# An adaLN block with a routed FFN: a new order of the first loads, later Q/K units, and one later row scaling

### Which function is being tuned?

```
silu(c) @ wmod -> sa, ca, ga, sb, cb, gb      # six vectors of 1024; |ga|, |gb| at least 0.25
h = layernorm(x) * (1 + ca) + sa
x = x + ga * causal_attention(h)              # 16 heads of 64, D = 1024, S = 2048
h = layernorm(x) * (1 + cb) + sb
x = x + gb * (shared_swiglu(h) + routed_swiglu(h))   # 8 experts, top 1, I = 2048
```

### Which lines change?

The first loads are issued in another order: x tiles 0 to 3 one by one among the wmod tiles, the others and wv after them, wv behind the thirteenth product with a semaphore for each quarter, the tiles of the third vector (wm) behind the eighth normalization, and the second wqk block at the ninth tile of the loop. The diagonal tiles move from VectorE to ScalarE, and tile 0's statistics and normalization go in between the last wmod tiles. Only units 0 to 3 are computed in the loop; every head pair then computes its own units 4 to 7 and the next one's 0 to 3, and VectorE's order follows. The rows of expert 2 are scaled behind the products of expert 1 instead of before them. Two loads of the shared expert's weights move to step 24 of the last head pair.

```diff
@@ sync: first loads
                 e.dma_start(il_h.ap().rearrange("(p b) w -> p (b w)", p=128),
                             il0_h.ap()).then_inc(d_il0, 16)
+                e.wait_ge(a_nx, 8)
                 load_wm(16)
                 load_wm(17)
@@ tensor
                 def project_v(t):
-                    if t == 0:
-                        e.wait_ge(ld_wv, 64)
                     e.wait_ge(a_T, t + 1)
...
                     for dc in range(DC):
+                        if t == 0 and dc % 2 == 0:
+                            e.wait_ge(ld_wv[dc // 2], 16)
...
                     if t:
                         project_v(t - 1)
-                    if t and t % 4 == 0:
-                        unit(2 * (t // 4 - 1))
-                        unit(2 * (t // 4 - 1) + 1)
+                    if t in (4, 8):
+                        unit(t // 2 - 2)
+                        unit(t // 2 - 1)
                 project_v(NB - 1)
-                unit(6)
-                unit(7)
...
-                nu = 8
+                nu = 4
@@ scalar
-                e.wait_ge(v_mod, 6)
-                for t in range(4):
-                    load_x(t)
-                e.wait_ge(p_bc, DC)
-                e.copy(sa_bc[:], S2[0][:]).then_inc(a_bc, 1)
-                for t in range(4, NXT):
-                    load_x(t)
...
+                for n in range(2 * DC):
+                    e.wait_ge(v_mod, n + 1)
...
+                    if n >= 2:
+                        e.wait_ge(p_bc, n - 1)
+                    e.activation(diag[n % 2][:], identb[:], AF.Identity,
+                                 scale=modc[:, n:n + 1]).then_inc(a_dg, 1)
+                    if n in (5, 7, 10, 11):
+                        load_x((5, 7, 10, 11).index(n))
+                    if n == 10:
+                        e.wait_ge(p_bc, DC)
+                        e.copy(sa_bc[:], S2[0][:]).then_inc(a_bc, 1)
+                    if n == 13:
+                        spread_of(0)
+                        normal(0, xt[0][:])
+                for t in range(4, NXT):
+                    load_x(t)
...
                 for t in range(NB):
-                    spread_of(t)
-                    normal(t, xt[t % NXT][:])
+                    if t:
+                        spread_of(t)
+                        normal(t, xt[t % NXT][:])
@@ vector: front
                 for n in range(2 * DC):
                     modulate(n)
-                    if n == 0:
-                        e.wait_ge(d_id, 16)
-                    if n >= 2:
-                        e.wait_ge(p_bc, n - 1)
-                    e.wait_ge(v_mod, n + 1)
-                    e.tensor_scalar_mul(diag[n % 2][:], identb[:],
-                                        modc[:, n:n + 1]).then_inc(v_dg, 1)
+                    if n == 11:
+                        e.wait_ge(ld_x[0], 16)
+                        stats(0, xt[0])
...
-                    if t in (6, 10, 14):
-                        keep_unit(2 * (t - 6) // 4)
-                        keep_unit(2 * (t - 6) // 4 + 1)
-                keep_unit(6)
-                keep_unit(7)
+                    if t in (6, 10):
+                        keep_unit(t // 2 - 3)
+                        keep_unit(t // 2 - 2)
@@ vector: attention
                 for fc in range(FC):
                     g = fc * NTC
-                    u = 8 * (fc + 1)
+                    u = 8 * fc + 4
...
-                    if more:
-                        keep_unit(u)
+                    keep_unit(u)
                     if fc:
                         scale_z(g - 1)
-                    side_work(g)
-                    if more:
-                        keep_unit(u + 1)
+                    keep_unit(u + 1)
                     scale_z(g)
                     keep_z(g + 1)
...
@@ vector: experts
                     if ex in SLICED:
                         products("s", ex)
-                        if ex + 1 < E8:
+                        if 1 < ex < E8 - 1:
                             scale_rows(ex + 1)
                     products("e", ex)
-                    if ex == 0:
-                        scale_rows(1)
+                    if ex < 2:
+                        scale_rows(ex + 1)
@@ gpsimd
-                e.wait_ge(v_mod, 8)
-                for i in range(4):
-                    e.dma_start(wv[:, i * 2048:(i + 1) * 2048],
-                                wv_h.ap()[:, i * 2048:(i + 1) * 2048]
-                                ).then_inc(ld_wv, 16)
-                load_qk(0)
-                e.dma_start(gwb[:], gw_h.ap()).then_inc(d_gw, 16)
...
-                load_qk(1)
...
+                e.wait_ge(v_mod, 13)
+                for i in range(4):
+                    e.dma_start(wv[:, i * 2048:(i + 1) * 2048],
+                                wv_h.ap()[:, i * 2048:(i + 1) * 2048]
+                                ).then_inc(ld_wv[i], 16)
+                load_qk(0)
+                e.dma_start(gwb[:], gw_h.ap()).then_inc(d_gw, 16)
...
                     if t >= 2:
                         cast(e, t - 2)
+                    if t == 8:
+                        load_qk(1)
...
-                        if fc == 7:
-                            e.wait_ge(p_u, 8 * FC)
-                            load_sh(e, 4)
-                            load_sh(e, 5)
+                    if i % NPAIR == 24 and fc == FC - 1:
+
+                        e.wait_ge(p_u, 8 * FC)
+                        load_sh(e, 4)
+                        load_sh(e, 5)
```

More of the change, by code:

```diff
@@ L260, in build_nc @@
         d_cast = sem("d_cast")
-        ld_wv = sem("ld_wv")
+        ld_wv = [sem(f"ld_wv{i}") for i in range(4)]
         ld_qk = [sem(f"ld_qk{i}") for i in range(2)]
@@ L279, in build_nc @@
             "p_T", "a_T", "p_v", "a_v", "p_u", "v_u", "g_one", "v_eps"))
-        v_dg, p_bc, a_bc, g_ones = (sem(n) for n in (
-            "v_dg", "p_bc", "a_bc", "g_ones"))
+        a_dg, p_bc, a_bc, g_ones = (sem(n) for n in (
+            "a_dg", "p_bc", "a_bc", "g_ones"))
         p_s, a_exp, g_sel, p_pv, v_za, v_zb = (sem(n) for n in (
@@ L484, in _ @@
                     v, c = n // DC, n % DC
-                    e.wait_ge(v_dg, n + 1)
+                    e.wait_ge(a_dg, n + 1)
                     for hf in range(2):
@@ L835, in normal @@
                                  ).then_inc(a_nx, 1)
+                for n in range(2 * DC):
+                    e.wait_ge(v_mod, n + 1)
+                    if n == 0:
+                        e.wait_ge(d_id, 16)
+                    if n >= 2:
[12 more added lines that the diff above has]
+                    load_x(t)
+                e.wait_ge(p_bc, 2 * DC)
+                e.wait_ge(v_eps, 2)
+                e.activation(ca_bc[:], S2[1][:], AF.Identity, bias=onec[:]
+                             ).then_inc(a_bc, 1)
                 def keep_hT(t):
@@ L1024, in _ @@
                     modulate(n)
-                    if n == 0:
-                        e.wait_ge(d_id, 16)
-                    if n >= 2:
-                        e.wait_ge(p_bc, n - 1)
-                    e.wait_ge(v_mod, n + 1)
-                    e.tensor_scalar_mul(diag[n % 2][:], identb[:],
-                                        modc[:, n:n + 1]).then_inc(v_dg, 1)
+                    if n == 11:
+                        e.wait_ge(ld_x[0], 16)
+                        stats(0, xt[0])
                 for t in range(NB + 1):
-                    if t < NB:
+                    if 0 < t < NB:
                         e.wait_ge(ld_x[t % NXT], 16 * (t // NXT + 1))
@@ L1094, in _ @@
                     g = fc * NTC
-                    u = 8 * (fc + 1)
+                    u = 8 * fc + 4
                     more = fc + 1 < FC
                     keep_z(g)
-                    if more:
-                        keep_unit(u)
+                    keep_unit(u)
                     if fc:
                         scale_z(g - 1)
-                    side_work(g)
-                    if more:
-                        keep_unit(u + 1)
+                    keep_unit(u + 1)
                     scale_z(g)
                     keep_z(g + 1)
[L1107 to L1111, removed]
+                    keep_unit(u + 2)
+                    side_work(g)
+                    keep_unit(u + 3)
                     scale_z(g + 1)
-                    side_work(g + 2)
                     keep_z(g + 2)
@@ L1116, in _ @@
                         keep_unit(u + 4)
+                    side_work(g + 1)
+                    if more:
                         keep_unit(u + 5)
+                    side_work(g + 2)
                     scale_z(g + 2)
-                    side_work(g + 3)
                     if more:
                         keep_unit(u + 6)
+                    side_work(g + 3)
                     keep_z(g + 3)
```

### Where does the old version spend its time?

One profiled execution on the slowest core, in us unless ns is written; L12 is line 12 of the kernel. 1 busy time (PEld: TensorE's weight loads), 2 busy tenths in 40 slices (PEclk: granted clock), 3 DMA queues, 4 the chain that ended last, 5 costly groups with the idle time before them and its releaser, 6 DMA issues.

```text
span 1531.5 us, 23814 instructions; the slowest of 8 cores (1509.1 to 1531.5 us)
## 1 busy us (share of the span) xinstructions
PE 1381.4 (90%) x8080; PEld 718.9 (47%) x8080; DVE 586.0 (38%) x974; ACT 539.5 (35%) x799; POOL 388.4 (25%) x540
## 2 busy tenths in 40 slices
PE   3298999999999888499989999999999999999996
PEld 2144333333332244244537548557567576476453
DVE  6555465667443378123122223132232232232222
ACT  0365678787777846110211102202201111111010
POOL 2254111212121246620222121220221121212131
PEclk9999999999999999799989999999999999999998
DMA  9999144433342498997969968977978988889683
GB/s 277 236 161 114 55 107 102 134 102 110 56 70 63 75 268 284 154 155 154 162 124 185 152 150 172 165 157 165 169 162 169 184 159 154 176 166 154 141 290 109
DMA packets 67426, 235.08 MB, mean 153 GB/s; under 512 B 12000, under 2 KB 12016, under 8 KB 66928
## 3 DMA queue, kind: packets, MB, share of 16 engines
q0 software_dynamic: 43088, 155.25, 56.7%
q1 hardware_dynamic: 19616, 65.73, 13.3%
q10 hardware_dynamic: 4608, 12.58, 2.6%
HBM read 327.88 MB, written 46.19 MB: 244 GB/s over the span
## 4 chain that ended last, share of the span: by engine, by line
PE 76%; DMA 10%; ACT 4%; issue 3%; DVE 3%; POOL 1%; another core or an unknown queue 1%; ACTq 0%; SPq 0%; DVEq 0%; POOLq 0%
PE S L697 35%; PE ut L750 10%; PE z L750 8%; PE ut L506 7%; PE S L565 5%; PE z L589 5%; PE S L524 3%; PE z L594 3%; DMA wf<-wmod 3%; DMA xw<-x 3%; ACT PT L885 2%; DMA y<-XR,il_s 1%; DMA wqk<-wqk 1%; DMA ring<-wrt 1%
## 5 line engine op out<-in xcount | busy, mean ns | idle before, releaser
L931 ACT ACTIVATE sil<-S 128x384 f32<-128x384 f32 (+2 forms) x240 | 109.3, 456 | 701.5 <-PE S L697 685.7
L697 PE MATMUL S<-XgT,ring 128*128 128x384 bf16 x2048 | 337.2, 328 | 6.7 <-DVE act L1227 4.8
L1227 DVE TENSOR_TENSOR act<-sil,S 128x384 bf16<-128x384 f32 (+2 forms) x240 | 122.2, 510 | 432.1 <-PE S L697 404.9
L697 PEld LDWEIGHTS S<-XgT,ring 128*128 128x128 bf16 x2048 | 201.1, 98 | 141.1 <-issue 10.8
L697 PE MATMUL S<-Hb,shw 128*128 128x256 bf16 (+1 forms) x1792 | 229.3, 290 | 13.9 <-DVE act L1227 13.8
L885 ACT ACTIVATE PT<-S 128x1024 bf16<-128x1024 f32 x224 | 212.4, 1029 | 41.5 <-PE S L565 41.1
L697 PEld LDWEIGHTS S<-Hb,shw 128*128 128x128 bf16 x1792 | 175.6, 98 | 67.4 <-issue 21.5
L320 POOL DMA_DIRECT2D ring<-wrt x168 | 90.0, 538 | 414.4 <-PE S L697 341.3
L1342 POOL TENSOR_SCALAR_AFFINE_SELECT PT<-PT 128x256 bf16<-128x256 bf16 x128 | 69.1, 549 | 255.6 <-ACT PT L885 204.2
L565 PE MATMUL S<-Qb,Kb 64*128 64x512 bf16 (+3 forms) x640 | 114.5, 352 | 14.7 <-ACT PT L885 12.2
L506 PE MATMUL ut<-Hb,wqk 128*128 128x512 bf16 x512 | 120.2, 379 | 2.2 <-DMA wqk<-wqk 2.2
(11 more groups left out here) (114 smaller groups left out, 1293.0 us busy)
## 6 DMA issues: line engine op xcount, KB each, us to landing
ring<-wrt POOLq DMA_DIRECT2D x168, 512.0 KB, 12.8
wm<-wmod SPq DMA_DIRECT2D x32, 512.0 KB, 5.0
wbf<-wrt POOLq DMA_DIRECT2D x24, 512.0 KB, 9.6
shw<-wsh POOLq DMA_DIRECT2D x24, 512.0 KB, 11.6
ring<-wbf POOLq DMA_DIRECT2D x24, 512.0 KB, 6.9
wf<-wmod SPq DMA_DIRECT2D x16, 512.0 KB, 11.3
xt<-x ACTq DMA_DIRECT2D x16, 512.0 KB, 21.8
xw<-x SPq DMA_DIRECT2D x16, 512.0 KB, 5.8
```

The source lines that it names most:

```text
L697: mm = e.matmul(out, w[:, m * 1024 + dc * 128: m * 1024 + (dc + 1) * 128], rhs, start=(dc == 0), stop=(dc == DC - 1), skip_group_check=True)
L931: e.activation(sil[q % 2][:, 0:n], S2[q % 2][:, 0:n], AF.Silu).then_inc(a_sl, 1)
L1227: e.tensor_mul(act[:, a0 + ic * n:a0 + (ic + 1) * n], sil[q % 2][:, 0:n], S2[q % 2][:, 512:512 + n]).then_inc(v_act, 1)
```

### What were the times without the change?

| what | value |
|---|---|
| time, median of 3 | 1529.32 us (1525.97 to 1529.61) |
| the profiled execution's own time | 1533.06 us |
| its span, slowest core (core 5) | 1531.5 us |
| spans of the other cores | 1509.1 to 1525.8 us |
| TensorE matmul busy | 1381.4 us (90%) |
| VectorE busy | 586.0 us (38%) |
| ScalarE busy | 539.5 us (35%) |
| GpSimd busy | 388.4 us (25%) |
| DMA | 235.08 MB, mean 153 GB/s |
| mean granted TensorE clock, core 5 | 0.978 |

### What did the forecast say?

Loads bound the kernel up to the first transposition, then TensorE apart from waits for hb; 17 + 8 + 1 + 5 - 3 = 28 us, from 1529 us to 1501 us, range 1489 to 1517 us.

### Faster or slower?

New time over old: 1.0039, so close to no change.

The kernel became slower: 1535.32 us median of 20 runs, against 1529.14 us for the kernel before, median of 20. The ratio is 1.0039 with a 95% interval of 1.0020 to 1.0058. In some executions the cores of a die run at a lower clock and take longer; the ratios, and the times given for the experiments, leave those executions out. The profiled execution took 1529.86 us, at the lower end of its runs; its slowest core spans 1528.0 us at a mean granted clock of 0.975. One profile therefore can't show a difference of 6 us in the total. Stage boundaries show it better.

The account below looks back on a forecast made before the run.

Parts of the forecast that it names:

- The first loads: Start of the kernel: with loads reordered, the first V projection ends near 60 us instead of 77.5, saving 17 us.
- From there TensorE sets the pace: Projection loop after the first V projection: TensorE limits it, except waiting for hb after each pair of early units.
- Fewer pairs of units in the loop: Projection loop: pairs of units fall from three to two, so about 8 us of waits and slow projections go.
- The units just in time: Attention: units needed at once after a head-pair boundary may stall behind VectorE's copies, 3 us lost over seven boundaries.
- boundary stalls with a slower clock behind them: Attention boundaries: TensorE stalls several microseconds at each and the clock falls, taking all the gain: 1536 us; slower 0.03.
- The four units in the last head pair: Last head pair of attention: four moved units, 1.73 us each, hide only in part; 1 to 2 us gained.
- The third expert's rows: Expert stage: scaling these rows after the products removes the 4.8 us wait on act; counted as 5 us gained.

### Why was the prediction wrong?

The forecast was 1501 us, 28 us faster; measured were 1535.3 us, 6 us slower. The main cause is twofold, and each half was undone by itself in an experiment. With the copies of the last expert's weights moved out of the front, and nothing else, the changed kernel took 1511.1 us (0.9895 of the kernel before, where the changed kernel has 1.0039), because the x tiles then landed in 9.4 us (median) instead of 36.5. With VectorE's copy of the next unit (the Q or K of 512 tokens) put ahead of its side work, and nothing else, it took 1526.8 us (0.9976), because attention shrank from 386.8 to 378.5 us. With both it took 1504.1 us (0.9839).

**The first loads (17 us forecast) were right in size, and in mechanism on some of the cores.** The first V projection ended at 60.2 us instead of 77.5, near the 60 that the byte count gave. The forecast took wv as the last thing to arrive, at 57 us; its last quarter landed at 55.9 to 58.7 us over the cores. The count took wv at 4.2 MB, its size in f32, while the profile, from which the rates came, counts its four loads at 512 KB each, 2.1 MB. On three of the eight cores the projection did wait, 2.1 to 3.1 us, for the last quarter of wv. On the slowest core it did not: wmod's last rows landed at 41.9 us, where about 38 was forecast, tile 1 was transposed only at 53.9 us, and the projection ran from there without a wait, so the hit is partly luck.

**"From there TensorE sets the pace" is the step that failed.** The prediction took the rest of the projection loop over from the old trace, less one pair of units. In the new kernel the loop was paced by x: VectorE's statistics waited 34.1 us for x tiles and TensorE 26.3 us for hb, the normalized tile, where that core of the kernel before had no wait for x in the loop. The bytes were counted up to the first projection and no further. In the kernel before, ten x tiles had landed by 73.5 us and the first copy to HBM was issued at 70.8 us. In the new one the first copy was issued at 53.7 us, 0.3 us after the fifth x tile had landed and with half of wv still under way; by 73.5 us seven x tiles had landed, and 14 in the new order without the copies. GpSimd issues a copy per tile as it passes through the loop, so the earlier start of the loop also brought the copies earlier, onto the same DMA engines as x and wv. That the meeting, and not the copies alone, is the cause was shown from both sides: without copies in the front the first score came at 132.1 us in the new kernel, and at 163.6 us in the old one, which had started at 163.2 us with them.

From 79 to 131 us eight x tiles and eight copies landed, mixed, with three wm tiles and a wqk block. The Trainium skill, on the page "DMA: Bandwidth & Descriptors", section "Queues, rings and completion order", says that each DMA engine goes round robin over the queues that have work for it. This trace agrees as far as it goes: x (issued by ScalarE) and the copies (issued by GpSimd) are on different queues, and about one x tile landed for each copy. How the engines share out the packets is not shown.

**Fewer pairs of units in the loop (8 us forecast) came out as a wait for something else.** VectorE's wait for the units fell, but the x tiles took its place, so TensorE's wait on hb rose from 18.5 to 26.3 us. Only with the copies gone did that wait fall, to 12.5 us. The term was also too large, by a misreading: the prediction took three of the five old waits for six to seven us each, but the three inside the loop were 2.34 us each, and the longest wait, 8.9 us, stood ahead of the first V product. With the copies gone, the time from the first V product to the first score was 79.4 us instead of 90.8. Less the 6.9 us of the four units moved out (1.73 us each), that is 4.5 us, not 8. The larger gain of the start made up for it: 17 and 8 us forecast and the 6.9 us would have brought the first score from 163.2 to 131.3 us, and without the copies it came at 132.1.

**The units just in time (3 us of loss forecast over seven boundaries) were mis-sized.** The first seven head pairs took 340.8 us instead of 326.1: 14.7 us, with the same eight units each. Moving VectorE's side work behind the unit's copy gave 8.2 us back (332.6 us). The other 6.5 us are the new places themselves, as the kernel with the units back at their old places shows (325.9 us); they match the 6.6 us that TensorE still waited for the copies of units to Kb, at most 0.7 us at a time. The forecast had seen VectorE's copies there, which include those of z (the value products), and overlooked the side work, 2.6 us of products of the wmod tiles (wm) and then a clamp, which stood in the same place of VectorE's order. The stall also costs what follows it: in the 8 us around the first boundary TensorE was busy 5.8 us and its granted clock averaged 0.80, where 1.00 (the 2.4 GHz level) stood in the 8 us before (length, busy us of PE, PEld, DVE, ACT and POOL, then clock, DMA share, GB/s):

```profile
196.00:204.00 8.00, 7.66 (x42) 2.66 (x41) 5.29 (x8) 5.70 (x9) 3.46 (x6) 1.00 0.38 131
204.00:212.00 8.00, 5.79 (x25) 1.71 (x23) 4.05 (x11) 2.97 (x5) 1.71 (x4) 0.80 0.79 177
```

With the side work behind the copy the granted clock stayed at 1.00 there, and over all of attention it averaged 0.995 instead of 0.987 (median of the cores). An estimate from these numbers accounts for most of the 8.2 us: waits on Kb 2.8 us shorter (9.4 to 6.6), waits on the copies of z 2.0 us shorter (2.5 to 0.5), and 0.008 of 387 us, 3.1 us, by the clock. The Trainium skill, on the page "TensorE: Matmul & The Clock Gate", Part 1, says that TensorE runs at 1.2 GHz after it has been idle. The records agree in direction: in the 3.0 us before the slow matmuls TensorE had waited 2.2 us, in three waits with single matmuls between, and after that a pair of score matmuls took 0.56 to 0.61 us instead of 0.39. The prediction had named this, boundary stalls with a slower clock behind them, as the way to a slower kernel, at 1536 us, and given it 3 chances in 100. That the time came so near to 1536 is chance: the boundaries cost 14.7 us, and the larger part of the missing gain, about 20 us at the first score, went to the copies.

**The four units in the last head pair (1 to 2 us gained) hid better than forecast, under a second effect.** That pair took 46.0 us with four units, 45.7 before and 42.7 with the units put back, so the four units cost 3.3 us of their 6.9 there and 3.6 were gained. The 3 us between 45.7 and 42.7 come from the two weight loads that no longer hold up GpSimd's masking at the pair's start, where TensorE had waited 2.2 us for it. The prediction had not seen that.

**The third expert's rows (5 us forecast) were right in mechanism, and in size for one core.** On the slowest core the 4.8 us wait of TensorE on act, the experts' activations, went and that stage shrank by 5.1 us; the median of the cores fell by 0.9 us. The profile's page shows one core, and this wait ran from 0.8 to 5.5 us over the cores.

The stages of the one profiled execution sum to 3.5 us lost up to the last value product and 1.9 us won behind it, less than the 6 us of the 20 runs. Another kernel with the same front program reached its first score 5.6 us later, so that execution may have had one of the quicker fronts; this was not shown.

### What carries over to other kernels?

When a stage is started earlier, count the bytes for the whole stage, not up to its first product: whatever is issued in step with that stage starts earlier too, and it meets the loads that had a lead before. Transfers that nobody needs soon belong where the DMA engines are idle; here 15 copies moved into attention were worth about 22 us (0.0144 of 1529) to the new order and, within the noise, nothing to the old. When work is moved "just in time", read the order of the engine that hands the result over: everything that stands ahead of the copy becomes TensorE's wait, and here a slower clock came after it.

### What did the runs show of the hardware that was not expected?

An x tile of 512 KB took a median of 36.5 us from issue to landing, and up to 59.8 us, beside the copies to HBM; without them 9.4 us and 20.2 us. Part of that is x tiles waiting behind x tiles: with the copies one landed every 7.4 us from 79 to 131 us, without them every 1.4 us from 63 to 71 us. The DMA engines were full meanwhile (busy share 1.01 at 192 GB/s from 75 to 100 us), while the first 40 us moved 281 GB/s at 0.90: the busier engines moved fewer bytes. The front also became uneven: with the copies in it the first score of one kernel came between 150.9 and 162.3 us over the cores, without them between 131.5 and 133.4.
